# Attention with a mixture-of-experts layer on eight cores: new step orders for all five engines and new buffer tables

**Profile.** The page is one execution under the profiler, slowest core; times in us unless marked ns, Lnnn a source line. Parts: engine busy times, 40 slices in busy tenths (PEclk is TensorE's granted clock), DMA queues, the critical chain, the costliest instruction groups (busy, mean ns, idle before and its releaser), DMA issues.

```text
span 102.2 us, 2601 instructions; the slowest of 8 cores (100.6 to 102.2 us)
## 1 busy us (share of the span) xinstructions
PE 94.2 (92%) x740; PEld 84.1 (82%) x740; DVE 71.0 (70%) x127; ACT 62.0 (61%) x109; POOL 58.9 (58%) x61
## 2 busy tenths in 40 slices
PE   3957999889999999989999999999999999999970
PEld 3945999789799799879868999779999897679960
DVE  4358659998899999998039997789961380425660
ACT  5014297867386698869986792745997929510300
POOL 5056849705997929935799369940519849060000
PEclk9997599999999999999999999999999999999998
DMA  0889999963433353495334790000000000000003
GB/s 22 116 226 340 278 260 334 325 213 100 112 103 109 128 168 91 136 229 172 105 107 95 116 297 18 0 0 0 6 0 0 0 0 6 0 0 0 0 6 106
DMA packets 6493, 11.05 MB, mean 108 GB/s; under 512 B 720, under 2 KB 1616, under 8 KB 6480
## 3 DMA queue, kind: packets, MB, share of 16 engines
q1 hardware_dynamic: 6480, 10.88, 38.4%
HBM read 10.62 MB, written 0.26 MB: 106 GB/s over the span
## 4 chain that ended last, share of the span: by engine, by line
PE 74%; DMA 7%; DVE 6%; issue 4%; SPq 4%; ACT 1%; DVEq 0%; ACTq 0%
PE ffn L674 27%; PE acc L649 17%; PE ring L767 8%; PE ring L776 8%; PE ring L786 7%; DMA raw<-experts 7%; PE ring L756 4%; SPq L344 2%; PE ffn L829 1%; DVE sg L618 1%; DVE qa L594 1%; PE ring L795 1%; SPq L336 1%; SPq L329 1%; DVE e_lo L299 1%
## 5 line engine op out<-in xcount | busy, mean ns | idle before, releaser
L299 POOL TENSOR_TENSOR e_lo<-raw,e_hi 128x512 fp32r<-128x512 f32 x19 | 25.5, 1359 | 8.9 <-ACT e_hi L418 8.9
L594 DVE TENSOR_REDUCE qa<-ring 128x2 fp32r<-128x1024 f32 x16 | 19.4, 1221 | 3.6 <-PE ring L767 3.4
L418 ACT ACTIVATE e_hi<-raw 128x512 fp32r<-128x512 f32 x36 | 21.5, 625 | 0.3 <-DMA raw<-experts 0.3
L674 PE MATMUL ffn<-x_hi,e_hi 128*128 128x256 f32 x96 | 19.9, 288 | 0.0
L474 ACT ACTIVATE probs<-ring 128x1024 f32<-128x1024 f32 x16 | 16.3, 1026 | 5.7 <-PE ring L776 5.6
L674 PE MATMUL ffn<-x_hi,e_lo 128*128 128x256 f32 x96 | 19.3, 282 | 0.0
L674 PE MATMUL ffn<-x_lo,e_hi 128*128 128x256 f32 x96 | 19.2, 281 | 0.0
L299 DVE TENSOR_TENSOR e_lo<-raw,e_hi 128x512 fp32r<-128x512 f32 x17 | 16.9, 998 | 2.1 <-ACT e_hi L418 2.1
L312 POOL TENSOR_TENSOR hid<-gu,wb 128x512 f32<-128x512 f32 x10 | 13.6, 1367 | 8.1 <-DVE h_lo L317 6.1
L674 PEld LDWEIGHTS ffn<-x_hi,e_hi 128*128 128x128 f32 x96 | 15.6, 189 | 1.2
L674 PEld LDWEIGHTS ffn<-x_hi,e_lo 128*128 128x128 f32 x96 | 14.7, 188 | 0.3 <-issue 0.2
(11 more groups left out here) (111 smaller groups left out, 137.7 us busy)
## 6 DMA issues: line engine op xcount, KB each, us to landing
raw<-experts SPq DMA_DIRECT2D x36, 256.0 KB, 4.4
w_raw<-w_proj SPq DMA_DIRECT2D x2, 160.0 KB, 4.9
xs<-x SPq DMA_DIRECT2D x2, 128.0 KB, 3.5
xs<-x SPq DMA_DIRECT2D x1, 256.0 KB, 5.4
wo_raw<-w_out SPq DMA_DIRECT2D x1, 256.0 KB, 5.4
out<-xs SPq DMA_DIRECT2D x2, 128.0 KB, 2.0
cs<-cos_sin SPq DMA_DIRECT2D x1, 64.0 KB, 3.8
```

The costliest lines, as they stand in the source:

```text
L299: on.tensor_tensor(e_lo[:, home, :], raw[:, RAW_HOME[k][0], :], e_hi[:, home, :].bitcast(F32), ALU.subtract).then_inc(done, 1)
L418: nc.scalar.activation(e_hi[:, home, :], raw[:, raw_home, :], ACT.Copy).then_inc(hi_done, 1)
L594: nc.vector.tensor_reduce(qa[:, b, head:head + 2, M_AT].bitcast(F32R), scores, AX.X, ALU.max, negate=True).then_inc(ring_by_dve, 1)
L674: mm = pe.matmul(dst, weights[:, c], half[:, c, :], start=part == 0 and c == 0, stop=part == 2 and c == DC - 1)
```

**Old kernel.**

| | before |
|---|---|
| median of 3 runs | 110.89 us |
| the three runs | 110.99, 103.63, 110.89 us |
| time of the profiled execution | 103.77 us |
| its span (slowest core, core 7) | 102.2 us |
| spans of the other cores | 100.6 to 101.2 us |
| granted TensorE clock, core 7 / the others | 0.979 / 0.998 to 1.0 |
| TensorE busy | 94.2 us (92%), 740 matmuls |
| VectorE busy | 71.0 us (70%) |
| ScalarE busy | 62.0 us (61%) |
| GpSimd busy | 58.9 us (58%) |
| DMA | 11.05 MB, mean 108 GB/s |

**Task.**

```python
def reference(x, w_attn, w_out, gate_kernel, gate_proj, up_proj, down_proj):
    xn = layernorm(x)                                  # x: (4, 512, 256) f32
    return x + attn(xn, w_attn, w_out) + ffn(xn, gate_kernel, gate_proj, up_proj, down_proj)

def attn(x, w_attn, w_out):                            # 16 query heads of 16, one key/value head
    qkv = x @ w_attn
    q, k, v = ...                                      # q: 16 heads; k, v: one head
    q, k = rotary(q), rotary(k)
    scores = jnp.matmul(q, jnp.swapaxes(k, -1, -2)) * hd ** (-0.5)
    return (softmax(scores) @ v).reshape(B, T, E) @ w_out

def ffn(x, gate_kernel, gate_proj, up_proj, down_proj):   # 32 experts, width 96, top 8
    weights, chosen = top_k(softmax(x @ gate_kernel), 8)
    weights = weights / weights.sum(-1)
    inter = silu(x @ gate_proj[e]) * (x @ up_proj[e])      # for the chosen experts e
    return sum over chosen e of weights[e] * (inter @ down_proj[e])
```

**Change tried.** All five lists of steps are written anew, and with them the two tables that say which pieces share a raw buffer and a split slot. What is computed, the instructions and their shapes stay as they are. On the transfer queue the other 256 rows of x go ahead of the first expert piece, the table of the rotary angles goes behind three expert pieces, and the expert pieces come in another order. On TensorE the down products 0 to 4 stand ahead of up 6 (before, 0 and 1 did), attention's ring units come in another order, and the last steps from down 17 on are the same. VectorE takes the weighting `hid` of pairs 3, 4, 5, 7, 8 and 9 besides 11 (before 8 and 11) and the split `h_lo` of pairs 1 and 11 (before 4, 5, 6, 9 and 11); the other pairs are GpSimd's. Pieces split by VectorE go from 17 to 16.

```diff
--- before.py
+++ after.py
@@ -53,64 +53,64 @@
 
 
 STEPS = {
-    "sp": [("x", 0), ("x", 1), ("cs",), ("w", 0), ("w", 1), ("load", 0), ("x_other",), ("load", 3), ("load", 1),
-           ("load", 4), ("load", 6), ("load", 7), ("load", 2), ("load", 9), ("load", 12), ("load", 13), ("load", 10),
-           ("load", 15), ("load", 19), ("load", 18), ("load", 22), ("load", 25), ("load", 24), ("load", 16), ("load", 8),
-           ("load", 21), ("load", 23), ("load", 14), ("load", 28), ("load", 5), ("load", 17), ("load", 11), ("load", 27),
-           ("load", 20), ("load", 31), ("load", 32), ("load", 26), ("load", 30), ("load", 33), ("load", 34), ("wo",),
-           ("load", 35), ("load", 29)],
+    "sp": [("x", 0), ("x", 1), ("w", 0), ("w", 1), ("x_other",), ("load", 0), ("load", 1), ("load", 4), ("cs",),
+           ("load", 3), ("load", 9), ("load", 15), ("load", 7), ("load", 6), ("load", 2), ("load", 13), ("load", 10),
+           ("load", 12), ("load", 5), ("load", 11), ("load", 16), ("load", 8), ("load", 26), ("load", 18), ("load", 24),
+           ("load", 25), ("load", 19), ("load", 27), ("load", 22), ("load", 30), ("load", 17), ("load", 14), ("load", 33),
+           ("load", 21), ("load", 34), ("wo",), ("load", 28), ("load", 35), ("load", 20), ("load", 29), ("load", 32),
+           ("load", 31), ("load", 23)],
     "pe": [("warm", 0), ("warm", 1), ("xT", 0), ("warm", 2), ("xT", 1), ("warm", 3), ("proj", 0), ("proj", 1),
-           ("gate", 0), ("up", 0), ("xT_other",), ("gate", 1), ("kvo",), ("up", 1), ("T1", 0), ("gate", 2), ("wq",),
-           ("up", 2), ("kT",), ("gate", 3), ("S", 0, 2), ("S", 0, 3), ("up", 3), ("S", 0, 1), ("gate", 4), ("S", 0, 0),
-           ("T1", 1), ("down", 0), ("up", 4), ("Tm", 0), ("S", 1, 1), ("down", 1), ("T1", 2), ("gate", 5), ("S", 1, 0),
-           ("sT", 0, 0), ("up", 5), ("sT", 0, 3), ("S", 1, 3), ("gate", 6), ("S", 1, 2), ("sT", 0, 2), ("up", 6),
-           ("Tm", 1), ("sT", 0, 1), ("gate", 7), ("T1", 3), ("up", 7), ("sT", 1, 3), ("PV", 0), ("S", 2, 2), ("down", 2),
-           ("sT", 1, 2), ("down", 3), ("S", 2, 1), ("down", 4), ("sT", 1, 0), ("gate", 8), ("sT", 1, 1), ("S", 3, 3),
-           ("up", 8), ("down", 5), ("S", 3, 2), ("gate", 9), ("S", 2, 0), ("up", 9), ("S", 2, 3), ("PV", 1), ("S", 3, 0),
-           ("down", 6), ("S", 3, 1), ("down", 7), ("Tm", 2), ("down", 8), ("Tm", 3), ("down", 9), ("sT", 2, 0),
-           ("down", 10), ("sT", 2, 1), ("down", 11), ("sT", 3, 0), ("down", 12), ("sT", 2, 2), ("gate", 10), ("down", 13),
-           ("sT", 2, 3), ("down", 14), ("sT", 3, 1), ("down", 15), ("turn", 0), ("up", 10), ("sT", 3, 3), ("sT", 3, 2),
-           ("gate", 11), ("PV", 2), ("down", 16), ("oT", 0), ("PV", 3), ("out", 0), ("down", 17), ("turn", 1), ("up", 11),
+           ("gate", 0), ("xT_other",), ("up", 0), ("kvo",), ("gate", 1), ("T1", 0), ("up", 1), ("kT",), ("gate", 2),
+           ("wq",), ("S", 0, 1), ("up", 2), ("S", 0, 3), ("gate", 3), ("S", 0, 2), ("up", 3), ("T1", 1), ("S", 0, 0),
+           ("gate", 4), ("S", 1, 3), ("S", 1, 2), ("up", 4), ("T1", 2), ("gate", 5), ("Tm", 0), ("S", 1, 1), ("down", 0),
+           ("S", 2, 2), ("down", 1), ("S", 1, 0), ("down", 2), ("sT", 0, 3), ("up", 5), ("sT", 0, 1), ("sT", 0, 0),
+           ("gate", 6), ("down", 3), ("Tm", 1), ("T1", 3), ("down", 4), ("sT", 0, 2), ("S", 2, 1), ("up", 6), ("PV", 0),
+           ("down", 5), ("S", 2, 0), ("sT", 1, 1), ("gate", 7), ("sT", 1, 0), ("S", 3, 0), ("up", 7), ("S", 3, 3),
+           ("S", 3, 2), ("down", 6), ("gate", 8), ("sT", 1, 2), ("down", 7), ("sT", 1, 3), ("down", 8), ("S", 2, 3),
+           ("up", 8), ("down", 9), ("Tm", 2), ("PV", 1), ("sT", 2, 1), ("gate", 9), ("turn", 0), ("up", 9), ("down", 10),
+           ("S", 3, 1), ("down", 11), ("sT", 2, 2), ("gate", 10), ("Tm", 3), ("sT", 2, 0), ("down", 12), ("sT", 3, 1),
+           ("up", 10), ("sT", 3, 3), ("down", 13), ("sT", 3, 0), ("gate", 11), ("sT", 3, 2), ("down", 14), ("sT", 2, 3),
+           ("down", 15), ("PV", 3), ("down", 16), ("oT", 0), ("PV", 2), ("out", 0), ("down", 17), ("turn", 1), ("up", 11),
            ("down", 18), ("oT", 1), ("down", 19), ("down", 20), ("out", 1), ("down", 21), ("down_last",)],
-    "act": [("w_hi", 0), ("x_hi", 0), ("x_hi", 1), ("hi", 0), ("hi", 3), ("take", "proj", 0), ("hi", 1),
-           ("take", "proj", 1), ("hi", 6), ("router_exp", 0), ("hi", 4), ("tanh", 0), ("hi", 7), ("x_other",),
-           ("router_exp", 1), ("tanh", 1), ("q_hi", 0), ("hi", 2), ("take", "kvo"), ("hi", 9), ("hi", 12), ("q_hi", 1),
-           ("take", "T1", 0), ("hi", 10), ("take", "wq"), ("tanh", 2), ("take", "kT"), ("h_hi", 0), ("tanh", 3),
-           ("hi", 19), ("hi", 13), ("hi", 15), ("take", "T1", 1), ("hi", 18), ("hi", 25), ("hi", 16), ("take", "Tm", 0),
-           ("hi", 22), ("tanh", 4), ("hi", 21), ("take", "T1", 2), ("hi", 8), ("hi", 14), ("exp", 0, 0), ("tanh", 5),
-           ("exp", 0, 3), ("h_hi", 1), ("hi", 5), ("tanh", 6), ("exp", 0, 2), ("h_hi", 2), ("hi", 17), ("hi", 11),
-           ("take", "Tm", 1), ("hi", 27), ("hi", 28), ("exp", 0, 1), ("take", "T1", 3), ("hi", 24), ("exp", 1, 3),
-           ("h_hi", 3), ("pvs", 0), ("hi", 20), ("exp", 1, 2), ("tanh", 7), ("hi", 31), ("h_hi", 4), ("exp", 1, 0),
-           ("exp", 1, 1), ("tanh", 8), ("hi", 30), ("hi", 32), ("tanh", 9), ("hi", 23), ("wo_hi",), ("hi", 29),
-           ("pvs", 1), ("hi", 33), ("hi", 35), ("h_hi", 5), ("take", "Tm", 2), ("hi", 26), ("take", "Tm", 3), ("h_hi", 6),
-           ("exp", 2, 0), ("hi", 34), ("exp", 2, 1), ("h_hi", 7), ("exp", 3, 0), ("h_hi", 8), ("tanh", 10), ("exp", 2, 2),
-           ("exp", 2, 3), ("exp", 3, 1), ("exp", 3, 3), ("h_hi", 9), ("exp", 3, 2), ("tanh", 11), ("pvs", 2), ("o_hi", 0),
-           ("h_hi", 10), ("pvs", 3), ("o_hi", 1), ("h_hi", 11)],
+    "act": [("x_hi", 0), ("w_hi", 0), ("x_hi", 1), ("hi", 0), ("hi", 1), ("hi", 4), ("take", "proj", 0),
+           ("take", "proj", 1), ("hi", 3), ("router_exp", 0), ("tanh", 0), ("router_exp", 1), ("x_other",),
+           ("take", "kvo"), ("q_hi", 0), ("hi", 6), ("hi", 15), ("hi", 9), ("hi", 7), ("tanh", 1), ("take", "T1", 0),
+           ("take", "kT"), ("hi", 2), ("hi", 10), ("take", "wq"), ("tanh", 2), ("q_hi", 1), ("hi", 12), ("tanh", 3),
+           ("hi", 5), ("hi", 13), ("take", "T1", 1), ("h_hi", 0), ("tanh", 4), ("hi", 24), ("hi", 16), ("hi", 11),
+           ("h_hi", 1), ("take", "T1", 2), ("hi", 27), ("take", "Tm", 0), ("hi", 18), ("hi", 8), ("tanh", 5), ("h_hi", 2),
+           ("hi", 25), ("hi", 22), ("exp", 0, 3), ("hi", 26), ("exp", 0, 1), ("hi", 19), ("exp", 0, 0), ("tanh", 6),
+           ("take", "Tm", 1), ("take", "T1", 3), ("exp", 0, 2), ("hi", 30), ("hi", 14), ("hi", 21), ("pvs", 0),
+           ("h_hi", 3), ("exp", 1, 1), ("hi", 17), ("tanh", 7), ("exp", 1, 0), ("hi", 35), ("hi", 28), ("h_hi", 4),
+           ("exp", 1, 2), ("tanh", 8), ("h_hi", 5), ("exp", 1, 3), ("hi", 31), ("take", "Tm", 2), ("hi", 33), ("pvs", 1),
+           ("hi", 34), ("hi", 23), ("exp", 2, 1), ("hi", 20), ("h_hi", 6), ("hi", 29), ("h_hi", 7), ("tanh", 9),
+           ("exp", 2, 2), ("take", "Tm", 3), ("h_hi", 8), ("hi", 32), ("exp", 2, 0), ("exp", 3, 1), ("tanh", 10),
+           ("wo_hi",), ("exp", 3, 3), ("exp", 3, 0), ("exp", 3, 2), ("tanh", 11), ("exp", 2, 3), ("h_hi", 9), ("pvs", 3),
+           ("o_hi", 0), ("h_hi", 10), ("pvs", 2), ("o_hi", 1), ("h_hi", 11)],
     "dve": [("stats", 0), ("mean", 0), ("stats", 1), ("mean", 1), ("xn", 0), ("xn", 1), ("w_hi", 1), ("x_lo", 0),
-           ("x_lo", 1), ("stats", 2), ("stats", 3), ("mean", 2), ("lo", 3), ("lo", 1), ("logits",), ("xn_other",),
-           ("lo", 6), ("lo", 4), ("sg", 0), ("rope_q_sum", 0), ("gu", 0), ("chosen",), ("weights", 0), ("q_lo", 0),
-           ("sg", 1), ("rope_k",), ("rope_q_sum", 1), ("weights", 1), ("rope_k_sum",), ("lo", 9), ("k_parts",), ("gu", 1),
-           ("sg", 2), ("q_lo", 1), ("gu", 2), ("shuffle", 0), ("max", 0, 2), ("max", 0, 3), ("max", 0, 1), ("sg", 3),
-           ("lo", 13), ("max", 0, 0), ("gu", 3), ("shuffle", 3), ("lo", 16), ("max", 1, 1), ("sg", 4), ("gu", 4),
-           ("shuffle", 2), ("max", 1, 0), ("lo", 22), ("sg", 5), ("max", 1, 3), ("max", 1, 2), ("gu", 5), ("lo", 5),
-           ("shuffle", 1), ("sg", 6), ("lo", 11), ("gu", 6), ("max", 2, 2), ("lo", 24), ("max", 2, 1), ("lo", 17),
-           ("sg", 7), ("h_lo", 4), ("lo", 27), ("gu", 7), ("max", 3, 3), ("sg", 8), ("max", 3, 2), ("max", 2, 0),
-           ("max", 2, 3), ("lo", 23), ("max", 3, 0), ("max", 3, 1), ("h_lo", 5), ("sg", 9), ("lo", 33), ("gu", 8),
-           ("h_lo", 6), ("hid", 8), ("lo", 34), ("sg", 10), ("gu", 9), ("o_tok", 0), ("lo", 26), ("gu", 10), ("sg", 11),
-           ("o_lo", 0), ("h_lo", 9), ("o_tok", 1), ("gu", 11), ("hid", 11), ("o_lo", 1), ("h_lo", 11), ("sum",)],
-    "pool": [("rstd", 0), ("rstd", 1), ("w_lo", 0), ("w_lo", 1), ("lo", 0), ("rstd", 2), ("rope_q", 0, 0), ("rope_q", 0, 1),
```

(30 more changed lines are left out.)

**Effect.** The kernel now needs 2.3% more time.

| | before | changed |
|---|---|---|
| median | 107.28 us (4 runs) | 106.03 us (4 runs) |
| all runs | 110.99, 103.63, 110.89, 103.67 | 105.56, 105.09, 106.5, 106.92 |
| ratio, 95% interval | | 1.0231 (1.0123 to 1.0339) |
| profiled execution | 103.77 us | 105.56 us |
| its span, slowest core | 102.2 us | 103.8 us |

Beside fresh runs of the kernel before on another chip the changed kernel was at 1.0124 (1.0063 to 1.0185). It is slower, by 2.3% in the one measurement and 1.2% in the other; whether by more than 2% is not settled.

What follows compares the result with a forecast made beforehand. TensorE was taken to bound the kernel almost end to end, busy 94.16 of 102.20 us. The sum was 103.77 - 0.6 (middle) - 0.2 (start) = 103.0 us, range 101.0 to 111.2.

Steps and rivals of the forecast that it cites:

- TensorE gets the same matmuls, so its work stays: Whole span: TensorE's busy time of 94.16 us stays, and only idle time between and part of the start can move.
- The tail: Last steps from down 17 on: the same as before, so the 3.23 us idle in the last 6.20 stay.
- The start: First products at some 12 us: x rows sooner make the second product safer, projection sets the start; 0.2 us either way.
- The early down products: Around 42 us: three more down products ahead of up 6, 2.1 us of filler, win back 0.6 of 1.36 us idle.
- The low end of the range, 101.0 us: Between 10 and 20 us: without the clock dip to 0.87 the time would be about 1 us less.
- the other side: Queries and down pieces asked for too early: three new TensorE waits reach the end, 106 us; chance 0.15 of over 2% slower.

Runs made afterwards that it cites:

- the second measurement: The changed kernel run once more, unaltered, beside fresh runs of the kernel before on another chip: 105.58 us, ratio 1.0124 (1.0063 to 1.0185).

**Why the forecast of a small gain was wrong.**

The forecast was 103.0 us for a run like the profiled one of 103.77, and the kernel became slower: 106.03 against 103.65 us, a ratio of 1.0231 (1.0123 to 1.0339), and 1.0124 (1.0063 to 1.0185) on another chip. That 106.03 us lies inside the range given says nothing for the forecast: the range reached up to 111.2 us for the sake of a median like 110.89, and not by any term of the sum.

The main cause: between 18 and 28 us VectorE is held up by GpSimd. The new orders put three of GpSimd's splits of expert pieces (1.3 us each) beside three VectorE steps that read two operands from SBUF or scale one: the weights, the second sum of the rotated queries and their low halves. In core 0 these took 1.71, 1.65 and 1.42 us, and within 0.02 us the same in every other core; in the kernel before 0.39, 0.55 and 0.55, as two of them lay in a pause of 4.3 us of GpSimd and the third started just ahead of a split. VectorE comes late to the row maxima that empty TensorE's buffers, TensorE waits for them for 1.2 and 0.6 us, and in 24 to 32 us it does 6.03 us of work where it did 7.83. With four of GpSimd's splits cut to an eighth and nothing moved the three steps took 1.82 us together, VectorE reached the maxima 2.6 us sooner (6.1 us behind the first of the three instead of 8.7), both waits were gone, and the kernel was at 0.9863 of the kernel before (0.9789 to 0.9936) where the changed kernel beside it was at 1.0124.

The Trainium skill's page SBUF — State Buffer, section Who interferes with whom, says that a VectorE instruction with two inputs in SBUF, or in one of its two-port modes, and a GpSimd instruction that reads SBUF exclude each other for a whole instruction, and that the later one waits. The trace agrees: a step of 0.55 us that starts 0.12 us behind a split of 1.36 us takes 1.65 us. In the kernel before it was the other way about: a split that starts 0.03 us behind a step of 0.55 us takes 1.67 us instead of 1.3. The same section says that a reduction does not contend, and the maxima take 1.2 us with and without GpSimd beside them.

Point by point:

- TensorE gets the same matmuls, so its work stays, the forecast said. The count stayed at 740, but the time of a matmul did not. Behind the hole (the two waits on VectorE, with four transposes between them) the granted clock fell in four of eight cores, in the worst to 0.61 over 32 to 36 us, which is most of that stretch at 1.2 GHz instead of 2.4: 20 matmuls in a core where the clock fell, 30 in one where it did not. The fall costs 1.2 us (69.2 against 68.0 us from the transpose in the middle of the hole to the last product). With matmuls of zeros in the hole the clock was at 1.00 in all cores from 24 to 40 us, and over the executions that the ratios count 17 of 72 cores had a mean clock under 0.99, against 25 of 48 of the changed kernel. With a hole of 1.8 us put into the kernel before it fell in two of eight. The Trainium skill's page TensorE: Matmul & The Clock Gate, section What's actually happening, has two clock levels and says that it is activity that holds the higher one; these traces agree, though the same hole left the clock up in the other cores. I had counted the clock only as a dip of the start that might or might not come.
- The tail was to stay as it is. It did: 4.6 us from the last down product to the end, 4.8 before.
- The start was to move by 0.2 us either way. In core 0 TensorE was ahead by 0.95 us of work at 24 us, over the eight cores by about 0.5 in the median, so this was sized too small, on the good side. The first gate product came no earlier (10.85 us in core 0 against 10.72). What went away were waits behind it: in the kernel before seven of eight cores waited 0.3 to 1.6 us there for split weights or for the other rows of x, in the changed one four waited 0.2 to 0.5 us and four not at all. The forecast had put the first products at some 12 us, which is where the slowest core had them (12.65); the others began at 9.7 to 10.7.
- The early down products were to win back 0.6 us of idle time in the middle. The size was too large, and that it was these products that won it no run tested: from 40 to 50 us TensorE was idle for 0.04 us instead of 0.33 in core 0, so 0.29 us, and as much in the other cores.
- The low end of the range, 101.0 us, was drawn from a start without a dip of the clock, worth about 1 us. That working gives 102.0.
- The step that failed is the one that is missing from the sum: new waits of TensorE on VectorE stood in it at nothing, and they took 1.8 us in every core. The sum took the gains at the place where the kernel before had idle time, and put new waits into the other side as a chance of 0.15 only. Queries and scores had been asked for earlier, and GpSimd's list had been rewritten beside VectorE's; both were in the diff. The stretch from 20 to 32 us had to be priced with VectorE's rows laid beside GpSimd's. That other side was named rightly, new waits on VectorE passed on to the end. That its figure of 106 us came out is partly luck: it was made of 3 us of waits, where there were 1.8 us of them, a fall of the clock worth 1.2 us in half of the cores, and gains of over 1 us; and that one engine would hold the other up was not in it.

The sum with what was measured, for a core without a fall: -0.95 + 1.80 - 0.29 = +0.56 us, where the median span of such cores went from 101.0 to 101.6. With the fall it is 101.6 + 1.2 = 102.8, where three of the four such cores ended at 103.0 to 103.1. The slowest core reached the hole a microsecond later than the others besides and ended at 103.8.

What did not explain it: with the low half of x put back ahead of the statistics the ratio was 1.0194 (1.0143 to 1.0246), no better than with the change as it is; and with a gate product and its input moved ahead of the wait it was 1.0158 (1.0093 to 1.0223), as the wait came back in pieces, 2.1 us in all, at the next buffers to be filled. VectorE is behind by then, and in these two runs it did not help to change the order of its work.

What stays open: how much of the ratio is the clock's. The matmuls of zeros took the fall away in every core of the trace, and the ratio was 1.0098 (1.0060 to 1.0137), which cannot be told from 1.0124. An estimate from the spans says that it is the smaller part: in the second measurement the cores with a mean clock of 0.99 or more ended at 101.9 us in the median, against 101.0 in the kernel before, and the slowest core of each execution at 103.75 against 102.6. So 0.9 us of the 1.15 are lost without any low clock; in five of seven executions of the kernel before the slowest core had a low clock too. The slowest core in the trace with the zeros owed its time to a late start at a low clock, with its first gate product at 12.86 us where the other cores had it at 10.3 to 12.3.

**What to carry to other kernels.**

Where VectorE and GpSimd both work out of SBUF, a busy sum for each tells nothing; lay their rows side by side in time, and where a short VectorE step that reads its operands from SBUF starts just behind a GpSimd split, add the rest of the split to it (the steps ended 0.4 to 0.6 us behind the split's end). The row maxima, which read PSUM, needed no such allowance. When TensorE is nearly full, a new order can gain at most its small idle time but can open holes anywhere, so look first for the engine that is full in the stretch from which work is asked earlier. A hole in TensorE is not priced by its own length alone, as the clock may fall behind it in some cores, and the slowest core is what counts.

**What the hardware showed that I had not expected.**

- A hole of 1.2 and 0.6 us with four short transposes between was enough for a fall of the clock, but not in every core: in nine of sixteen cores in the two traces of the changed kernel, and in one of eight with the low half of x put back, although the two waits were the same within 0.02 us in all. The fall cost 1.2 us there, and 1.6 us in the kernel before with a hole (66.8 against 65.2 us for the same work).
- Two VectorE steps on 128x32 numbers took 1.71 us beside a GpSimd split and the product behind it, and 0.39 us without them: more than four times as long.
- The cores of one execution start the first gate product some 3 us apart (9.7 to 12.65 us in the kernel before, 10.3 to 12.9 in the one with matmuls of zeros). In the late cores TensorE waited for the normalised rows of x, and VectorE for the transfer of x (1.1 us of waiting in TensorE in core 7 of the kernel before, 2.5 us in core 5 with the zeros). In four of the eight traces the slowest core was the one that started last.
- The low clock of the start goes with such a late start. In the eight traces nine cores began the first gate product at 12.31 us or later, and all nine had a low clock between 6 and 18 us; in the other 55 it is recorded as 1.00 there. As the dip itself makes the core later, this does not say which comes first, and no run tested it. The record does not show all of it: the first 20 matmuls of zeros follow each other at 0.21 us at a clock noted as 1.00, and nine of the same shape at 27.32 us in the run with zeros in the hole at 0.12.
